# A decoder's first, second and fourth stage: order of ScalarE's copies, of the first loads and of GpSimd's bias additions

### What is the reference?

```python
# L0_attn: 4 heads of 128 by name, but scores are taken over all 512 columns
q = _rope((x @ q_w.T + q_b) * scale); k = _rope(x @ k_w.T + k_b); v = x @ v_w.T + v_b
o = softmax(q @ k.T) @ v @ o_w.T
x = layernorm(x + o)
# L0_xattn: 8 heads of 64 channels, queries from x, keys and values from ctx
ret = gamma * einsum('bhql,bhdl->bhdq', softmax(qh.T @ kh * 64 ** -0.5), vh)
x = layernorm(x + ret)
...
# L1_attn: 16 heads of 32, causal (scores of the other side become -10000)
scores = triu(einsum('bsnh,btnh->bnst', k, q) / sqrt(32)) + -10000 * tril(ones, -1)
x = layernorm(x + einsum('bnkq,bknh->bqnh', softmax(scores, axis=2), v) @ Wo + bo)
```

### What does the change do?

In the first stage the weights' column tiles of the queries are loaded in another order and by another queue (only tile 0 by ScalarE's, the others by the sync engine's, between x and the tables and behind them), the first weight tile is split right after the first tile of x, and the first projection takes its matmuls x tile by x tile. In the second stage ScalarE's copy of step n stands ahead of the exponential of step n. In the fourth stage GpSimd's four bias additions of a batch are taken two by two, at the start of another group's scores, and the first third of a batch's first projection waits for the four high parts and three low parts of x, its second third for the fourth low part.

```diff
@@ -304,11 +304,19 @@
 
         @block.sync
         def _(sp):
+
             for f in range(NF):
                 sp.dma_start(x_raw[0][:, f], rows(xT_in[0])[:, f]).then_inc(xt_loaded[f], 16)
-            for tile, source in ((bias[:], qk_bias), (bias_turned[:], qk_bias_turned), (cosT[:], cos), (sinT[:], sin),
-                                 (v_column[:], v_bias)):
+
+            def q_weights(c):
+                sp.dma_start(columns(w_raw[0], c), columns(rows(qk_wT[0]), c)).then_inc(q_loaded[c], 16)
+
+            q_weights(1)
+            for tile, source in ((bias[:], qk_bias), (bias_turned[:], qk_bias_turned), (cosT[:], cos), (sinT[:], sin)):
                 sp.dma_start(tile, source).then_inc(consts, 16)
+            q_weights(2)
+            q_weights(3)
+            sp.dma_start(v_column[:], v_bias).then_inc(consts, 16)
             for c in range(NF):
                 sp.dma_start(columns(w_raw[1], c), columns(rows(qk_wT[1]), c)).then_inc(k_loaded[c], 16)
             sp.dma_start(v_raw, rows(v_w)).then_inc(v_loaded, 16)
@@ -365,11 +373,10 @@
 
         @block.scalar
         def _(act):
-            for c in range(NF):
-                act.dma_start(columns(w_raw[0], c), columns(rows(qk_wT[0]), c)).then_inc(q_loaded[c], 16)
-
-            def x_highs(b):
-                for f in range(NF):
+            act.dma_start(columns(w_raw[0], 0), columns(rows(qk_wT[0]), 0)).then_inc(q_loaded[0], 16)
+
+            def x_highs(b, tiles=range(NF)):
+                for f in tiles:
                     act.wait_ge(xt_loaded[f], 16 * (b + 1))
                     if b and f == 0:
                         act.wait_ge(v_ready, b * NT)
@@ -390,8 +397,9 @@
                 act.wait_ge(p_turned, b * NT + t + 1)
                 act.activation(pT[:, 0, t], banks[t][:], ACT.Copy).then_inc(p_high, 1)
 
-            x_highs(0)
+            x_highs(0, (0,))
             w_highs(0)
+            x_highs(0, (1, 2, 3))
             w_highs(1)
             w_highs(2)
             for b in range(B):
@@ -455,8 +463,9 @@
                 dve.wait_ge(p_high, b * NT + t + 1)
                 dve.tensor_tensor(pT[:, 1, t], banks[t][:], pT[:, 0, t].bitcast(F32), ALU.subtract).then_inc(p_low, 1)
 
-            x_lows(0, range(NF))
+            x_lows(0, (0,))
             w_lows(0)
+            x_lows(0, (1, 2, 3))
             w_lows(1)
             dve.wait_ge(consts, 16 * 5)
             for b in range(B):
@@ -529,7 +538,19 @@
                     pe.wait_ge(p_low, (b - 1) * NT + t + 1)
                 transpose_tiles(pe, banks[t], probs[:, t].rearrange("p (s n) -> p s n", s=NT), ident).then_inc(p_turned, 1)
 
-            for o in range(NQ):
+            def project_first():
+
+                to = take("qk", 0, 0)
+                pe.wait_ge(w_high, 1)
+                for k in range(NF):
+                    for n, (a, c) in enumerate(((0, 0), (1, 0), (0, 1))):
+                        pe.wait_ge(*((x_high, k + 1), (w_low, 1), (x_low, k + 1))[n])
+                        last = pe.matmul(to, wT[:, a, k, 0, 0:P], xT[:, c, k], start=k == 0 and n == 0,
+                                         stop=k == NF - 1 and n == 2)
+                last.then_inc(qk_ready, 1)
+
+            project_first()
+            for o in range(1, NQ):
                 project(0, o)
             pe.wait_ge(v_loaded, 16)
             pe.wait_ge(o_loaded, 16)
@@ -793,12 +814,7 @@
             past.over(act)
             for n in range(ALL + TILES + 1):
                 g, k = divmod(n, TILES)
-                if n < ALL:
-                    act.wait_ge(neg_ready, n + 1)
-                    if n >= 4:
-                        act.wait_ge(p_turned, n - 3)
-                    act.activation(probs[:, n % 4], banks[n % 3][:], ACT.Exp, bias=neg[:, g % 2, k:k + 1],
-                                   accum_out=total[:, g % 2, k:k + 1]).then_inc(probs_ready, 1)
+
                 t = n - LAG
                 if 0 <= t < ALL and t % TILES in BY_ACT:
                     act.wait_ge(p_turned, t + 1)
@@ -806,6 +822,12 @@
                         act.wait_ge(o_ready, t // TILES - 1)
                     to, source = turned_tile(t)
                     act.activation(to, source, ACT.Copy).then_inc(kept_by_act, 1)
+                if n < ALL:
+                    act.wait_ge(neg_ready, n + 1)
+                    if n >= 4:
+                        act.wait_ge(p_turned, n - 3)
+                    act.activation(probs[:, n % 4], banks[n % 3][:], ACT.Exp, bias=neg[:, g % 2, k:k + 1],
+                                   accum_out=total[:, g % 2, k:k + 1]).then_inc(probs_ready, 1)
                 if k == 0 and g >= 2:
                     j = g - 2
                     act.wait_ge(spread_ready, j + 1)
@@ -1758,16 +1780,19 @@
                 b, g = divmod(G, NF)
                 if b and g == 3:
                     norm.root(pool, b - 1)
+
+                if G % NF in (2, 0):
+                    past_b = (G - 1) // NF
+                    if G == 2:
+                        pool.wait_ge(past.norm.normed, B * NT)
+                        pool.wait_ge(bias_kept, 1)
+                    pool.wait_ge(x_turned, (past_b + 1) * NF)
+                    pool.wait_ge(scores_ready, (G - 1) * STEPS + 1)
+                    for t in (0, 1) if G % NF else (2, 3):
+                        pool.tensor_tensor(X[:, past_b, t, :], X[:, past_b, t, :], o_bias[:], ALU.add).then_inc(biased, 1)
                 if 1 < G < GROUPS:
                     stack(pool, G, 0, 1)
                     stack(pool, G, 1, 1)
-                if G == 2:
-                    pool.wait_ge(past.norm.normed, B * NT)
-                if g == 2:
-                    pool.wait_ge(bias_kept, 1)
-                    pool.wait_ge(x_turned, (b + 1) * NF)
-                    for t in range(NT):
-                        pool.tensor_tensor(X[:, b, t, :], X[:, b, t, :], o_bias[:], ALU.add).then_inc(biased, 1)
 
         @block.scalar
         def _(act):
@@ -1984,10 +2009,14 @@
                 if n == 0:
                     if G < NF:
                         first.wait_split(pe, j, G)
-                    pe.wait_ge(x_low, (G // NF + 1) * NF)
+                    pe.wait_ge(x_high, (G // NF + 1) * NF)
+
+                    pe.wait_ge(x_low, G // NF * NF + 3)
                     pe.wait_ge(qk_low, 2 * G + j)
                     if G % NF == 2 and j == 0:
                         pe.wait_ge(v_kept, G // NF * NT + 3)
+                if n == 1:
+                    pe.wait_ge(x_low, (G // NF + 1) * NF)
                 for k in range(NF):
                     last = pe.matmul(banks[6][:], w[a][:, k, at], xT[:, c, k], start=n == 0 and k == 0, stop=n == 2 and k == NF - 1)
                 if n == 2:
```

### What did one profiled run look like?

The page is one execution under the profiler, slowest core; times in us unless marked ns, Lnnn a source line. Parts: engine busy times, 40 slices in busy tenths (PEclk is TensorE's granted clock), DMA queues, the critical chain, the costliest instruction groups (busy, mean ns, idle before and its releaser), DMA issues. The chain is left out here.

```text
span 1756.2 us, 26408 instructions
## 1 busy us (share of the span) xinstructions
PE 1598.3 (91%) x8812; PEld 1123.8 (64%) x8812; DVE 1277.8 (73%) x2261; ACT 946.1 (54%) x1945; POOL 734.1 (42%) x707
## 2 busy tenths in 40 slices
PE   7999998999867999998989999899898989999995
PEld 5788875555524566665666566666656766677774
DVE  6466656666788899996686685874849999767574
ACT  3221226776666676666566464563634555555542
POOL 5034264777622453534432222322123245555553
PEclk9999999999988999999999999999899999999998
DMA  6200018533020000003312121121223100000000
GB/s 216 72 1 24 1 48 225 181 99 97 26 96 1 1 1 1 1 1 109 86 56 73 37 73 55 55 73 37 86 83 106 49 10 1 0 25 19 7 24 25
DMA packets 66850, 95.73 MB, mean 55 GB/s; under 512 B 12176, under 2 KB 28688, under 8 KB 66716
## 3 DMA queue, kind: packets, MB, share of 16 engines
q1 hardware_dynamic: 58460, 80.40, 15.0%
q0 software_dynamic: 6144, 12.60, 2.8%
q10 hardware_dynamic: 2112, 1.05, 0.2%
HBM read 56.25 MB, written 4.19 MB: 34 GB/s over the span
## 5 line engine op out<-in xcount | busy, mean ns | idle before, releaser
L2967 PE MATMUL bank<-fp_xT,fp_weights_values 128*128 128x512 f32 x704 | 187.3, 405 | 10.9 <-DVE fp_gate L2870 9.3
L1802 ACT ACTIVATE causal_probs<-bank,causal_neg 128x512 f32<-128x512 f32 (+3 forms) x256 | 134.3, 531 | 104.1 <-DVE causal_neg L1872 70.2
L2967 PEld LDWEIGHTS bank<-fp_xT,fp_weights_values 128*128 128x128 f32 x704 | 129.8, 190 | 56.5 <-DVE fp_gate L2870 17.3
L2994 PE MATMUL bank<-fp_wd,fp_hT 128*128 128x512 f32 x528 | 133.8, 394 | 4.6 <-DVE X L2892 3.5
L1145 POOL DMA_DIRECT2D causal_qS<-causal_qk x96 | 48.8, 515 | 204.1 <-DVE causal_qk L1137 204.1
L838 DVE TENSOR_REDUCE heads_neg<-bank 128x1 f32<-128x512 f32 x128 | 86.3, 677 | 61.5 <-PE bank L889 61.4
L2879 DVE SCALAR_TENSOR_TENSOR fp_up<-bank,fp_weights_scales,fp_up 128x512 f32<-128x512 f32 x132 | 99.1, 751 | 43.8 <-ACT fp_up L2777 36.8
L800 ACT ACTIVATE heads_probs<-bank,heads_neg 128x512 f32<-128x512 f32 x128 | 88.2, 690 | 77.1 <-DVE heads_neg L838 77.1
L2994 PEld LDWEIGHTS bank<-fp_wd,fp_hT 128*128 128x128 f32 x528 | 98.5, 188 | 29.0 <-issue 6.6
L1530 PE MATMUL bank<-weights_raw,ternary_qT 128*128 128x512 bf16 x448 | 107.7, 387 | 6.7 <-ACT weights_raw L637 3.8
L2039 PE MATMUL bank<-eye,causal_probs 128*128 128x128 f32 x640 | 103.3, 287 | 4.8 <-ACT causal_pT L1784 3.5
(11 more groups left out here) (266 smaller groups left out, 4167.5 us busy)
## 6 DMA issues: line engine op xcount, KB each, us to landing
pairs_xd<-X SPq DMA_DIRECT2D x64, 128.0 KB, 2.6
pairs_cd<-in_ctx SPq DMA_DIRECT2D x64, 128.0 KB, 2.7
causal_qS<-causal_qk SPq DMA_DIRECT2D x96, 64.0 KB, 2.8
causal_qS<-causal_qk POOLq DMA_DIRECT2D x96, 64.0 KB, 2.5
causal_kS<-causal_qk SPq DMA_DIRECT2D x96, 64.0 KB, 2.8
causal_kS<-causal_qk POOLq DMA_DIRECT2D x96, 64.0 KB, 2.5
X<-in_x SPq DMA_DIRECT2D x4, 1024.0 KB, 6.8
heads_cT<-in_ctxT SPq DMA_DIRECT2D x4, 1024.0 KB, 5.6
```

Of the source, the lines that this page charges most:

```text
L1802: act.activation(probs_of(i)[:, h + one], view[:, one], ACT.Exp, bias=neg[:, G % 2, at:at + 1], accum_out=total[:, G % 2, at:at + 1]).then ...
L2967: last = pe.matmul(banks[4 + g][:], values[:, g, n % NI, of], xT[:, part, g], start=part == 0, stop=part == 1)
L2994: last = pe.matmul(banks[t][:], hT[:, n % SLOTS, a, t * P:(t + 1) * P], wd[:, c, i], start=i == 0 and k == 0, stop=i == NI - 1 and k == 2)
```

### How long did it take before?

| | |
|---|---|
| time, median of 3 runs | 1749.93 us (1749.37 to 1754.46) |
| profiled execution's own time; its span | 1758.02 us; 1756.2 us |
| TensorE matmul busy | 1598.3 us (91%) |
| VectorE, ScalarE, GpSimd busy | 1277.8 (73%), 946.1 (54%), 734.1 us (42%) |
| heads: exponentials of ScalarE (L800) | 128, 88.2 us busy |
| heads: TensorE's transposes (L80) | 512, 77.8 us busy, 21.0 us idle before them |
| causal: GpSimd's idle time before its copies of queries (L1145) | 204.1 us |

### What was predicted before the run?

TensorE, busy for 91% of the span, was taken as the bound, so its waits for other engines count. Start 2.9, heads 8.4 and causal attention 2 us sum to 13.3 us: 1737 us, 1729 to 1746 us 8 times in 10.

### Faster or slower?

The kernel now needs 1.3% less time.

The changed kernel takes 1729.12 us (median of 4 runs, 1728.52 to 1730.36); the kernel before took 1751.93 us beside it (4 runs, 1749.37 to 1754.46). The ratio is 0.9871 with a 95% interval of 0.9852 to 0.9890: 22.6 us less, 19.3 to 25.9. In the runs behind the medians given from here on, one of the kernel before took 2253.35 us and one with the bias additions moved alone 2255.85 us, both at a mean granted clock of TensorE of 0.65 of its full speed; the medians count them, the ratios and the gains leave them out.

A forecast was written before the change was run, and what follows sets the result against it.

The forecast's parts named there:

- Heads: Heads stage: ScalarE's copy ahead of the exponential cuts TensorE's 21.0 us of waits; GpSimd caps it near 0.6 us per pair, 8.4 us.
- The other side: Heads stage: the copy in front waits for its step's transposes, delaying the exponential, 0.3 us for half of 80 copies: 1757 us.
- GpSimd's bias additions: Causal attention: the bias additions move on GpSimd, which idles for long stretches there; counted as nothing.
- The first third on high parts only: Causal attention, a batch's projection: three waits for the last low part, 4.2 us, shrink about 0.7 us each, 2 us in all.
- The start: First stage: first rotation starts near 13.3 us instead of 16.13 us, after tables and one split; about 2.9 us, passed on.

### Why was the prediction right, and where it was not?

The forecast was 1737 us, 1729 to 1746 us, and faster with a chance of 0.80. Measured were 1729.12 us, faster, and inside the range by 0.12 us only: the gain of 22.6 us is larger than the 13.3 us that the terms added up to, and no part alone gave less than its term. The direction and the main cause were foreseen; that the range still held was luck. The main cause, ScalarE's copies ahead of its exponentials in the heads stage, was the one named; with that part alone the kernel took 1742.47 us beside 1752.74 us, a ratio of 0.9933, 11.7 us or half of the whole gain. The rest was in places whose price had been set too low.

- **Heads, 8.4 us forecast, 11.7 us measured (7.9 to 15.6), right in kind.** The forecast let ScalarE's copies come sooner and capped the gain at 0.60 us per pair, the time by which GpSimd's stacking was ready before the next pair's first score. TensorE's wait for copies went from 21.0 to 0.5 us, and a pair from 13.92 to 13.13 us. The limit behind it was also the one named, GpSimd's stacking: with half of one of its operations left out the pair fell on to 12.64 us. The timed interval holds 8.4 us too; that the size was off is read from the pair, 0.79 us shorter and not 0.60 us. The step that was mis-sized took GpSimd's lead of 0.60 us per pair as fixed. GpSimd's round runs from the pair's first score through ScalarE's copy of the spread to its own addition and the next stacking, and it shrank too: that copy came 2.39 us after the first score before (342.35 to 344.74 us) and 2.18 us after the change (338.08 to 340.26 us). 0.60 + 0.21 us is the 0.8 us that a pair lost. The timelines, before and after:

```profile
342.35 0.48 PE L889 MATMUL bank<-pairs_cH,pairs_xS 128*128 128x512 f32 x1
...
344.74 0.61 ACT L814 ACTIVATE heads_spread<-bank 128x512 f32<-128x512 f32 x1
```

```profile
338.08 0.50 PE L911 MATMUL bank<-pairs_cH,pairs_xS 128*128 128x512 f32 x1 [0.23 <-POOL pairs_xS L704]
...
340.26 0.59 ACT L836 ACTIVATE heads_spread<-bank 128x512 f32<-128x512 f32 x1
```

- **The other side, "the copy in front holds up the exponential", did not come.** The copy waited for transposes (24.8 us of ScalarE's idle time, 15 times), but ScalarE's waits for the maxima fell from 77.1 to 42.8 us, and TensorE's wait at the scores for the exponentials stayed at about 1 us (1.1 before, 1.3 after).
- **GpSimd's bias additions, "I count nothing for them", 5.3 us measured.** This step of the forecast was wrong. It asked whether GpSimd had time, not whom it holds up. In the trace before, two VectorE operations of 128x2 that otherwise take 0.17 us took 2.69 and 2.08 us, each until GpSimd's additions ended, and TensorE stood for 3.03 and 2.56 us behind them. Moved beside the scores of tile 3, whose maxima need no such operation, they meet only one operation, of 1.00 us: with that part alone the kernel took 1748.55 us beside 1752.74 us, 5.3 us less by the ratio. With the additions left in place and the operation done column by column it took 1748.40 us: it is these two operations that can't run at once. The Trainium skill, SBUF — State Buffer, section Who interferes with whom, states that a `tensor_scalar` in a two-port mode and a GpSimd operation lock each other out for the whole instruction; by that rule the 128x2 form waits, and the trace agrees, 2.69 us until GpSimd's end. It goes further than the rule's one instruction: the four additions take 1.25 to 1.28 us each, and two of them ended within those 2.69 us without letting the operation in.
- **The first third on high parts only, 2 us forecast, 4.0 us measured (2.3 to 5.6), and for another reason.** The forecast priced the length of the wait, 0.7 us for each of three waits. At the first, where TensorE's clock had not fallen before, this gave 0.04 us. At the two others the granted clock fell to 0.50 behind the wait of 1.39 us, and 8 matmuls took 3.78 us instead of 2.08 us; with a wait of 0.42 us in its place the clock stayed at 1.00, and they gained 2.87 and 2.63 us. The Trainium skill, TensorE: Matmul & The Clock Gate, section HAM oscillation, tells of a kernel whose waits for DMA between bursts of matmuls bring the slower clock each time; the trace agrees at two of the three waits, with 0.50 from 1028 to 1032 us, and not at the first, with 1.00 from 912 to 920 us. In the timed runs the mean granted clock was 0.970 to 0.979 before and 0.978 to 0.980 with the whole change, whose runs also lie closer together (1728.52 to 1730.36 us).
- **The start, 2.9 us forecast.** The rotation began at 13.80 us where 13.3 us were expected, since the last of the tables came in at about 13.2 us. With the same loads and this part alone it came in at about 12.5 us and the rotation began at 13.14 us, so the step held and the landing differs between executions. The heads stage began 2.6 us sooner in the trace of the change and 3.4 us sooner with this part alone, whose time was 5.4 us shorter (3.0 to 7.7). The mechanism holds; its size lies between these.

### What carries over to other kernels?

An engine with idle time can still cost time by what it locks out: where a short operation of one engine lasts many times its usual length, look at what ends with it on another. A wait of TensorE is to be priced together with the granted clock of the microseconds behind it, since taking away 1 us of waiting brought back nearly 3 us here, or nothing where the clock had not fallen. And a slack read from one round of a loop is not a cap while the change shortens the loop itself.

### What did the hardware show beyond what was expected?

Whether a VectorE `tensor_scalar` in SBUF is blocked by GpSimd depended on its number of columns: 128x1 took 0.15 us in the middle of GpSimd's additions (992.06 us in the trace before, additions from 991.51 to 996.50 us), and 128x2 took 2.69 and 2.08 us. The changed kernel still has one such meeting: a 128x4 operation of 1.00 us that ends with GpSimd's addition. Behind it TensorE waits for 2.22 us, where it waited for 1.39 us at the same place before.

```profile
1225.33 2.49 POOL L1792 TENSOR_TENSOR X<-X,causal_o_bias 128x512 f32<-128x512 f32 x2 [3.86 <-PE bank L2057]
1226.85 1.00 DVE L1897 TENSOR_SCALAR causal_neg<-causal_neg 128x4 f32<-128x4 f32 x1
...
1229.45 0.79 PE L2057 MATMUL bank<-causal_kS,causal_qS 96*128 96x512 f32 x1 [2.22 <-ACT causal_probs L1827]
```

The Trainium skill, VectorE: DVE Perf Modes, section Mode 2×_2P, states that the two-port mode splits the data in half along the outermost dimension that isn't one; that fits operations of two and four columns being held and those of one running through.
